# The first attention's product with the values: five matmuls over the whole array, or eight over column tiles

### What is the reference?

```python
q = x @ w_q + b_q                     # x is layer-normed, 2 x 1024 x 256
k = context @ w_k + b_k               # context is 2 x 77 x 192
v = context @ w_v + b_v
q, k, v = (t.reshape(B, -1, 16, 16) for t in (q, k, v))
scores = jnp.einsum('bqhd,bkhd->bhqk', q, k) * scale
weights = jax.nn.softmax(scores, axis=-1)
out = jnp.einsum('bhqk,bkhd->bqhd', weights, v).reshape(B, Lq, D)
return out @ w_o + b_o
```

### What does the change do?

`pv` now issues, for each pair of heads `n` of the half, two matmuls with 32 columns of weights, whose output goes to the partitions 32 n to 32 n + 31. The 154 keys of pair n lie in chunks n and n + 1, so no other chunk is read for it. The first matmuls of all four pairs are issued before the second ones. Beside this the order of the pieces on TensorE, VectorE, ScalarE and GpSimd is another one throughout; the pieces themselves are the same but for `pv`, and so are the waits in them.

```diff
                 w.wait_ge(s["vb"], 5 * (g // 4) + 5)
                 w.wait_ge(s["et"], 4 * g + 2 + a + 1)
                 P = hold(("pv", g), ("B", p), ("o", g + 1)) if a == 0 else PB[p]
-                full(P[:, a * 256:(a + 1) * 256],
-                     [(VB[:, c, a, :], ET[:, g % 2, a, c, :]) for c in range(5)]).then_inc(s["pv"], 1)
+
+                for c in range(2):
+                    for n in range(4):
+                        two_heads = slice(32 * n, 32 * n + 32)
+                        t = e.matmul(P[two_heads, a * 256:(a + 1) * 256], VB[:, n + c, a, two_heads],
+                                     ET[:, g % 2, a, n + c, :], start=c == 0, stop=c == 1)
+                t.then_inc(s["pv"], 1)
 
             def wo(g, p):
                 w.wait_ge(s["ldwo"], 16)
...
-            keys(0, 0); vals(0, 0, 1); tA(0, 2); vals(0, 1, 3); vals(0, 2, 0); q(0, 2); vals(0, 3, 1); vals(0, 4, 3)
-            sc(0, 0, 0, 0); sc(0, 0, 1, 1); sc(0, 1, 0, 1); sc(0, 1, 1, 0); r_scores(0); tE(0, 0, 0, 0)
-            tE(0, 0, 1, 1); tA(1, 1); tE(0, 1, 0, 0); pv(0, 0, 2); r_rank(3); tE(0, 1, 1, 1); q(1, 0); pv(0, 1, 2)
...
+            keys(0, 0); tA(0, 1); vals(0, 0, 2); vals(0, 1, 3); vals(0, 2, 0); q(0, 1); vals(0, 3, 2); vals(0, 4, 3)
+            sc(0, 0, 0, 0); sc(0, 0, 1, 1); tA(1, 0); sc(0, 1, 0, 1); q(1, 1); sc(0, 1, 1, 0); tE(0, 0, 0, 1)
+            tE(0, 0, 1, 0); r_scores(2); tE(0, 1, 0, 1); tE(0, 1, 1, 0); tA(2, 3); sc(1, 0, 0, 1); pv(0, 0, 0)
+            sc(1, 0, 1, 0); pv(0, 1, 0); r_rank(1); sc(1, 1, 0, 0); wo(0, 2); sc(1, 1, 1, 1); q(2, 0); r_perm(3)
...
```

More of the change, by code:

```diff
@@ L497, in f_o @@
                 t.then_inc(s["p_f"], 1)
-            keys(0, 0); vals(0, 0, 1); tA(0, 2); vals(0, 1, 3); vals(0, 2, 0); q(0, 2); vals(0, 3, 1); vals(0, 4, 3)
-            sc(0, 0, 0, 0); sc(0, 0, 1, 1); sc(0, 1, 0, 1); sc(0, 1, 1, 0); r_scores(0); tE(0, 0, 0, 0)
-            tE(0, 0, 1, 1); tA(1, 1); tE(0, 1, 0, 0); pv(0, 0, 2); r_rank(3); tE(0, 1, 1, 1); q(1, 0); pv(0, 1, 2)
-            r_perm(1); f_turn(3); wo(0, 2); f_kv(0, 3); f_kv(1, 1); sc(1, 0, 0, 0); sc(1, 0, 1, 1); tA(2, 0)
-            sc(1, 1, 0, 1); q(2, 2); sc(1, 1, 1, 0); tB(0, 0); tE(1, 0, 0, 1); tE(1, 0, 1, 0); w1(0, 0, 0)
@@ new lines, in tensor @@
+            sc(0, 0, 0, 0); sc(0, 0, 1, 1); tA(1, 0); sc(0, 1, 0, 1); q(1, 1); sc(0, 1, 1, 0); tE(0, 0, 0, 1)
+            tE(0, 0, 1, 0); r_scores(2); tE(0, 1, 0, 1); tE(0, 1, 1, 0); tA(2, 3); sc(1, 0, 0, 1); pv(0, 0, 0)
+            sc(1, 0, 1, 0); pv(0, 1, 0); r_rank(1); sc(1, 1, 0, 0); wo(0, 2); sc(1, 1, 1, 1); q(2, 0); r_perm(3)
+            tE(1, 0, 0, 1); tE(1, 0, 1, 0); tE(1, 1, 0, 1); tE(1, 1, 1, 0); tB(0, 1); pv(1, 0, 2); pv(1, 1, 2)
+            w1(0, 0, 3); w1(0, 1, 0); w1(0, 2, 1); w1(0, 3, 3); sc(2, 0, 0, 1); sc(2, 0, 1, 0); tA(3, 0); f_turn(1)
@@ new lines, in tensor @@
+            f_kv(0, 1); wo(1, 2); f_kv(1, 0); sc(2, 1, 0, 0); sc(2, 1, 1, 1); q(3, 3); w2(0, 0, 0, 2)
+            w2(0, 0, 1, 2); w2(0, 1, 0, 2); w2(0, 1, 1, 2); tE(2, 0, 0, 1); tE(2, 0, 1, 0); tB(1, 1); f_m(0)
+            tE(2, 1, 0, 1); tE(2, 1, 1, 0); f_q(2); sc(3, 0, 0, 1); w1(1, 0, 3); w1(1, 1, 1); sc(3, 0, 1, 0)
+            sc(3, 1, 0, 1); w1(1, 2, 3); w1(1, 3, 1); tC(0, 0); tE(3, 0, 0, 0); pv(2, 0, 3); pv(2, 1, 3)
+            sc(3, 1, 1, 0); f_c(); keys(1, 1); wo(2, 3); tE(3, 0, 1, 1); tE(3, 1, 0, 0); cs(0, 0); w2(1, 0, 0, 2)
@@ new lines, in tensor @@
+            ct(0); w2(1, 0, 1, 2); pv(3, 0, 1); tE(3, 1, 1, 1); w2(1, 1, 0, 2); pv(3, 1, 1); w2(1, 1, 1, 2)
+            wo(3, 3); cp(0, 0); tA(4, 1); vals(1, 0, 2); f_o(3); q(4, 1); tB(2, 2); tA(5, 3); w1(2, 0, 2); co(0)
+            w1(2, 1, 3); w1(2, 2, 2); w1(2, 3, 1); sc(4, 0, 0, 0); sc(4, 0, 1, 1); tC(1, 3); q(5, 0); tB(3, 2)
+            cs(1, 1); vals(1, 1, 3); sc(4, 1, 0, 1); sc(4, 1, 1, 0); w2(2, 0, 0, 3); w2(2, 0, 1, 3); w2(2, 1, 0, 3)
+            w2(2, 1, 1, 3); tE(4, 0, 0, 0); tE(4, 0, 1, 1); ct(1); vals(1, 2, 0); tE(4, 1, 0, 0); sc(5, 0, 0, 1)
@@ new lines, in tensor @@
+            vals(1, 3, 3); vals(1, 4, 0); tE(4, 1, 1, 0); w1(3, 0, 2); w1(3, 1, 3); w1(3, 2, 0); w1(3, 3, 1)
+            tE(5, 0, 0, 1); sc(5, 0, 1, 0); pv(4, 0, 2); tA(6, 3); sc(5, 1, 0, 1); pv(4, 1, 2); sc(5, 1, 1, 0)
+            cp(1, 0); w2(3, 0, 0, 1); wo(4, 2); co(1); tE(5, 0, 1, 1); w2(3, 0, 1, 1); q(6, 2); tE(5, 1, 0, 0)
+            tE(5, 1, 1, 1); tC(2, 3); w2(3, 1, 0, 1); w2(3, 1, 1, 1); pv(5, 0, 0); cs(2, 3); tB(4, 2); pv(5, 1, 0)
+            ct(2); tA(7, 1); w1(4, 0, 2); wo(5, 0); w1(4, 1, 3); w1(4, 2, 1); w1(4, 3, 2); sc(6, 0, 0, 0)
@@ new lines, in tensor @@
+            sc(6, 0, 1, 1); cp(2, 0); q(7, 3); tC(3, 1); co(2); sc(6, 1, 0, 1); sc(6, 1, 1, 0); w2(4, 0, 0, 2)
+            w2(4, 0, 1, 2); w2(4, 1, 0, 2); w2(4, 1, 1, 2); tE(6, 0, 0, 0); tE(6, 0, 1, 1); tB(5, 0); cs(3, 3)
+            tE(6, 1, 0, 0); ct(3); w1(5, 0, 1); tE(6, 1, 1, 1); w1(5, 1, 2); w1(5, 2, 0); w1(5, 3, 3)
+            sc(7, 0, 0, 0); sc(7, 0, 1, 1); cp(3, 1); pv(6, 0, 2); co(3); pv(6, 1, 2); sc(7, 1, 0, 1)
+            sc(7, 1, 1, 0); tC(4, 0); wo(6, 3); w2(5, 0, 0, 1); w2(5, 0, 1, 1); tE(7, 0, 0, 0); w2(5, 1, 0, 1)
@@ new lines, in tensor @@
+            tE(7, 0, 1, 1); tE(7, 1, 0, 0); w2(5, 1, 1, 1); tE(7, 1, 1, 1); cs(4, 2); tB(6, 0); pv(7, 0, 3); ct(4)
+            pv(7, 1, 3); tD(0, 1); w1(6, 0, 0); w1(6, 1, 1); w1(6, 2, 3); w1(6, 3, 2); wo(7, 0); cp(4, 1); tD(1, 3)
+            pr(0, 0, 2); w2(6, 0, 0, 3); w2(6, 0, 1, 3); tD(2, 0); co(4); w2(6, 1, 0, 3); w2(6, 1, 1, 3); tB(7, 2)
+            tD(3, 0); pr(0, 1, 1); tC(5, 3); w1(7, 0, 0); w1(7, 1, 2); w1(7, 2, 3); w1(7, 3, 0); cs(5, 1); tD(4, 2)
+            pr(0, 2, 3); ct(5); w2(7, 0, 0, 0); w2(7, 0, 1, 0); w2(7, 1, 0, 0); w2(7, 1, 1, 0); pr(0, 3, 2)
@@ L534, in bank @@
+            cp(5, 1); tC(6, 3); co(5); pr(0, 4, 0); cs(6, 2); pr(0, 5, 3); ct(6); pr(0, 6, 1); tC(7, 2); tD(5, 2)
+            cs(7, 0); cp(6, 2); ct(7); co(6); pr(0, 7, 3); pr(1, 0, 0); cp(7, 2); co(7); pr(1, 1, 1); tD(6, 2)
+            pr(1, 2, 2); tD(7, 3); pr(1, 3, 0); pr(1, 4, 1); pr(1, 5, 3); pr(1, 6, 2); pr(1, 7, 0)
         def bank(*piece):
@@ L943, in f_o @@
                 e.tensor_copy(M2[0:NK, :, :], two(bank("fO")[0:NK, :])).then_inc(s["d_f"], 1)
[L945 to L968, removed]
@@ L969, in vector @@
-            apply("Y", 4); lo("B", 5); hh(5, 0); stats("C", 4); hh(5, 2); apply("C", 4); hh(5, 3); o(6); cm(3)
-            smax(7, 0, 1); cn(3); smax(7, 1, 0); ssum(7, 0, 1); smax(7, 1, 1); x1(6); ssum(7, 1, 0); stats("B", 6)
-            ssum(7, 1, 1); apply("B", 6); y(5); stats("Y", 5); x3_(3); apply("Y", 5); cm(4); lo("B", 6); cn(4)
-            stats("C", 5); hh(6, 0); hlD(6, 1); hh(6, 2); apply("C", 5); stats("D", 0); o(7); hh(6, 3); hlD(6, 3)
-            x3_(4); apply("D", 0); x1(7); stats("B", 7); stats("D", 1); apply("B", 7); apply("D", 1); stats("D", 2)
@@ L974, in vector @@
-            y(6); lo("B", 7); apply("D", 2); stats("Y", 6); pa(0, 0); hh(7, 0); apply("Y", 6); stats("D", 3)
-            hlD(7, 1); hh(7, 2); x2D(6); hh(7, 3); hlD(7, 3); stats("C", 6); apply("D", 3); stats("D", 4)
-            apply("C", 6); cm(5); pa(0, 1); cn(5); y(7); apply("D", 4); stats("Y", 7); pa(0, 2); apply("Y", 7)
-            x3_(5); x2D(7); stats("D", 5); stats("C", 7); apply("D", 5); cm(6); apply("C", 7); pa(0, 3); cn(6)
-            pa(0, 4); pa(0, 5); x3_(6); cm(7); stats("D", 6); cn(7); apply("D", 6); pa(0, 6); x3_(7); stats("D", 7)
@@ L979, in vector @@
-            pa(0, 7); apply("D", 7); pa(1, 0); pa(1, 1); pa(1, 2); pa(1, 3); pa(1, 4); pa(1, 5); pa(1, 6); pa(1, 7)
+            setup(); stats("A", 0); mask(); apply("A", 0); kf(0); lo("A", 0); kbl(0); stats("A", 1); vb(0, 0)
+            vb(0, 1); apply("A", 1); vb(0, 2); ql(0); vb(0, 3); vb(0, 4); smax(0, 0, 0); smax(0, 0, 1); lo("A", 1)
+            stats("A", 2); smax(0, 1, 0); ssum(0, 0, 0); ssum(0, 0, 1); stats("A", 3); smax(0, 1, 1); ssum(0, 1, 0)
+            apply("A", 2); r_sign(); ql(1); ssum(0, 1, 1); r_expert(); smax(1, 0, 0); smax(1, 0, 1); o(0)
@@ new lines, in vector @@
+            lo("A", 2); r_position(); x1(0); smax(1, 1, 0); r_index(); smax(1, 1, 1); stats("B", 0); ssum(1, 0, 0)
+            ssum(1, 0, 1); ssum(1, 1, 0); ssum(1, 1, 1); apply("B", 0); apply("A", 3); f_stats(); ql(2); lo("B", 0)
+            r_pairs(); hlD(0, 1); f_norm(); hh(0, 0); hh(0, 2); o(1); lo("A", 3); smax(2, 0, 0); smax(2, 0, 1)
+            hh(0, 3); x1(1); hlD(0, 3); smax(2, 1, 0); smax(2, 1, 1); stats("B", 1); f_kv(0); f_kv(1); apply("B", 1)
+            ssum(2, 0, 0); ssum(2, 0, 1); ssum(2, 1, 0); ssum(2, 1, 1); y(0); stats("Y", 0); ql(3); lo("B", 1)
@@ new lines, in vector @@
+            apply("Y", 0); smax(3, 0, 0); x2D(0); stats("C", 0); smax(3, 0, 1); apply("C", 0); hh(1, 0)
+            ssum(3, 0, 0); f_m(); smax(3, 1, 0); hh(1, 2); ssum(3, 0, 1); hh(1, 3); f_q(); stats("A", 4); o(2)
+            smax(3, 1, 1); f_c(); ssum(3, 1, 0); kf(1); ssum(3, 1, 1); x1(2); kbl(1); apply("A", 4); stats("A", 5)
```

(82 more changed lines are left out.)

32 lines of the change are left out of this document (18 added, 14 removed).

### What does the profiler show before the change?

One profiled execution on the slowest core, in us unless ns is written; L12 is line 12 of the kernel. 1 busy time (PEld: TensorE's weight loads), 2 busy tenths in 40 slices (PEclk: granted clock), 3 DMA queues, 4 the chain that ended last, 5 costly groups with the idle time before them and its releaser, 6 DMA issues. The chain is left out here.

```text
span 342.3 us, 6115 instructions
## 1 busy us (share of the span) xinstructions
PE 290.3 (85%) x1928; PEld 262.6 (77%) x1928; DVE 281.0 (82%) x702; ACT 201.2 (59%) x639; POOL 182.0 (53%) x175
## 2 busy tenths in 40 slices
PE   2757858699999889999999899999999896887770
...
DVE  3999798999999999999959979659878878866650
...
PEclk9865798899999999999999999999999999999995
...
GB/s 192 242 53 111 16 37 119 89 0 34 1 2 113 204 54 3 31 2 0 33 1 3 0 2 26 5 3 2 0 61 46 47 4 1 0 2 62 61 49 77
...
## 3 DMA queue, kind: packets, MB, share of 16 engines
...
## 5 line engine op out<-in xcount | busy, mean ns | idle before, releaser
L1225 POOL TENSOR_TENSOR SM<-SM,nhalf 128x2 f32<-128x2 f32 x40 | 29.1, 726 | 53.8 <-DVE SM L583 52.5
L1057 ACT ACTIVATE E<-S,SX 128x77 f32<-128x77 f32 x128 | 39.5, 336 | 25.2 <-DVE SX L634 24.7
L1259 POOL TENSOR_TENSOR HL<-HF,HH 128x512 fp32r<-128x512 f32 x26 | 35.3, 1364 | 19.5 <-DVE HH L664 19.5
L254 PE MATMUL PB<-W2H,HH 128*128 128x256 f32 x128 | 37.7, 295 | 3.6 <-DVE HL L670 3.6
L254 PE MATMUL PB<-XTH,W1H 128*128 128x256 f32 x128 | 37.4, 292 | 1.0 <-DVE XTL L604 1.0
L247 PE MATMUL PB<-ET,VB 124*128 124x256 f32 x160 | 37.2, 380 | 1.1 <-ACT ET L1081 1.1
L254 PE MATMUL PB<-XTL,W1H 128*128 128x256 f32 x128 | 36.2, 283 | 0.0
L254 PE MATMUL PB<-XTH,W1L 128*128 128x256 f32 x128 | 36.2, 283 | 0.0
L254 PE MATMUL PB<-W2L,HH 128*128 128x256 f32 x128 | 35.7, 279 | 0.0
L254 PE MATMUL PB<-W2H,HL 128*128 128x256 f32 x128 | 35.7, 279 | 0.0
L1023 ACT ACTIVATE XN<-X,SM 128x256 f32<-128x256 f32 x32 | 19.5, 610 | 24.6 <-DVE SM L588 24.5
...
## 6 DMA issues: line engine op xcount, KB each, us to landing
...
```

The costliest lines, as they stand in the source:

```text
L254: t = e.matmul(dst, a, b, start=first and j == 0, stop=last and j == n - 1)
L1057: t = e.activation(Ei[:, h * NK:(h + 1) * NK], P[:, at:at + NK], ACT.Exp, bias=SX[:, i, 2, k:k + 1], accum_out=SX[:, i, 1, k:k + 1])
L1225: e.tensor_tensor(sm(K, g, 9), sm(K, g, 8), nhalf[:, :], ALU.pow).then_inc(s["rs" + K], 1)
L1259: e.tensor_tensor(HL[:, hs, :], HF[:, (4 * g + j) % 3, :, :], f(HH[:, hs, :]), ALU.subtract).then_inc(s["hlP"], 1)
```

### How fast was the old version?

| what | value |
|---|---|
| median of 3 runs | 343.8 us (343.29 to 344.16) |
| the profiled execution: its own time | 344.06 us |
| the profiled execution: its span in the trace | 342.3 us |
| TensorE matmuls (PE), busy | 290.3 us, 85% of the span |
| VectorE (DVE), busy | 281.0 us, 82% |
| ScalarE (ACT), busy | 201.2 us, 59% |
| GpSimd (POOL), busy | 182.0 us, 53% |
| mean granted TensorE clock | 0.95 of full speed |

### Faster or slower?

The kernel now needs 2.4% less time.

| | before | after |
|---|---|---|
| median | 343.59 us (4 runs, 343.29 to 344.16) | 335.46 us (4 runs, 335.1 to 336.94) |
| ratio to before | | 0.9758, 95% interval 0.9717 to 0.98 |
| profiled execution: its own time, its span | 344.06, 342.3 us | 336.94, 335.2 us |
| TensorE / VectorE busy | 290.3 / 281.0 us | 276.6 / 278.6 us |

A forecast was written before the change was run, and what follows sets the result against it. TensorE was taken as the limit from 75 to 262 us. A gain of 0.23 us on each of fourteen products, 3 us at most in all, led to 340.5 us as likeliest, range 330 to 350 us.

The forecast's parts named there:

- The size of the product: Product with the values on TensorE: from 2.32 us to 2.09 us each, a gain of 0.23 us.
- a staircase of nine slots: Product's sixteen passes start in program order; only neighbouring head pairs overlap, second pass beside first: 9 x 0.232 = 2.09 us.
- fast rival: Product: all four column tiles overlap fully, 0.93 us, 19 us off TensorE, near 334 us; no chance of its own given.
- The slot itself: Time of one pass in the product on TensorE, 0.232 us a record, expected about 0.23 us after the change.
- Time taken off TensorE in the middle counts: From 75 to 262 us TensorE, busy 180.5 of 187 us, is the limit, until VectorE takes over.
- The new order as a mere uncertainty: New order of the pieces on all engines: adds an uncertainty of some microseconds either way.
- VectorE would then be the limit and return about half: Middle stretch, with full tile overlap: of 19 us off TensorE, VectorE lets about half through, near 334 us.
- Slower, if the tiles did not overlap (363 us): Product: sixteen slots, 3.71 us, 1.39 us more for each of fourteen; slower by over 0.3% in all had chance 0.30.

### Why was the prediction right in its direction and wrong in its steps?

**Faster, and within the range.** It forecast 340.5 us, 330 to 350, faster with a chance of 0.55. Measured were 335.46 us, 8.1 us less for the 3.3 us forecast. The direction came out by luck, as the reasons for it did not hold: of its two parts, the shorter product alone made the kernel slower.

**The size of the product: mis-sized.** The forecast was that passes start in program order and a second pass on a busy column tile holds up those behind it, a staircase of nine slots: 2.09 us for 2.32. The product took 1.06 us, a gain of 1.26 us where 0.23 was forecast. Records start in fours 0.22 us apart, and with the loops exchanged, so that four passes of one tile follow one another in the program, it still took 1.11 us, where a strict order would need 13 slots, 3.0 us. The Trainium skill (TensorE: Matmul & The Clock Gate, "Part 3: Packing small matmuls — row/col tiling") says that matmuls start and end in program order without reordering. The four passes of a tile in a row beside those of three others do not fit with that here, and the measurement decides. Sixteen passes one by one at 0.232 us would be 3.71 us, so the tiling gives a factor of 3.5. The Trainium skill (TensorEngine Tiling (Array Packing), "Theoretical Speedup") gives up to 4 for 32 columns, and the trace agrees. The forecast's own fast rival, four slots and 0.93 us, was the right mechanism. The slot itself was read a little long: 0.232 us is the covered time by the number of records and holds the tail of the last one, while the ten records of an old product take 2.16 us from the first start to the start of the next piece (230.88 to 233.04), 0.216 us each.

**"Time taken off TensorE in the middle counts": wrong.** This was read from TensorE's 180.5 busy us of 187 in the stretch. With the new matmuls put into the old order of the pieces, the product shrank by 20 us in all and the kernel took 346.88 us, 1.5% more than the kernel before beside it. Up to group 6 each of the eight groups of tokens left the feed-forward layer within 0.6 us of where it had before. A high busy share does not show that the engine sets the pace: TensorE worked on products that no engine was yet waiting for, and when they got shorter, its idle time between 75 and 262 us grew from 6.5 to 18.2 us. 4.3 us of that is a longer wait for VectorE's multiplication behind the product (4.9 us for 0.6).

**The new order as a mere uncertainty: wrong.** It was taken as some microseconds either way, beside the real effect. With the old matmuls the new order costs 0.8% (345.32 us), with the new ones it turns a loss of 1.5% into a gain of 2.4%. **The main cause of the measured 8.1 us is the two together:** the column tiles shorten the product from 2.32 to 1.06 us, and with the new lists the pieces behind it start soon after it ends. With the short product VectorE's multiplication starts 0.3 to 1.0 us behind it in groups 2 to 6 in the new order, and 1.5 to 4.0 us behind it in the old. In the new order with the long product VectorE waited 7.1 us for it between 75 and 262 us; with the short one, not at all. Where only the product differs, in the new order, the time is 9.9 us apart (345.32 and 335.46), of 20.3 us taken off TensorE.

**"VectorE would then be the limit and return about half": the sum fits, the reason is not shown.** About half did come back. But in the old order 9 us less of VectorE, by sums in the softmax cut short, brought nothing (343.6 us beside 344.14), with the short product too (345.95 us), so there neither TensorE's nor VectorE's work alone sets the pace; ScalarE and GpSimd were not tried. In the new order half of the product's remaining matmuls left out, 6.4 us less of TensorE, gave no gain to be told (334.18 us beside 335.46), so little of TensorE's share is left there; what sets the rest was not tried. Which of the changes in the four engines' lists matter, the order or the PSUM banks given with it, was not tried either.

**Slower, if the tiles did not overlap (363 us): did not come about.** They overlap almost fully, 1.06 us a product for the 3.71 us of that case.
